# Transposes of the normalised tokens, and all that follows them, one half-slot later in each turn

## The edit

Three tables of positions are changed, and nothing else. On TensorE the transposes of the first two feature chunks go from half-slot 19 to 20, those of the third from 20 to 21, the query tiles from 21 to 22. ScalarE's and VectorE's steps on them move by one as well. The normalisation, GpSimd's steps, the stacking DMAs and the first `smax` on new queries keep their places in their lists. `lo 2` is the low part of the third chunk.

```diff
 PE_AT = {"turn 2": -5, "turn 3": -1, "by feature 1": 5, "turn 4": 5, "by feature 2": 7, "project 0": 13,
-         "project 1": 13, "features 01": 19, "features 2": 20, "tile A": 21, "tile B": 21, "tile C": 21}
-ACT_AT = {"round 0": 9, "round 1": 5, "round 2": 6, "features 0": 19, "features 1": 19, "features 2": 19,
-          "tile A": 21, "tile B": 21, "tile C": 21}
+         "project 1": 13, "features 01": 20, "features 2": 21, "tile A": 22, "tile B": 22, "tile C": 22}
+ACT_AT = {"round 0": 9, "round 1": 5, "round 2": 6, "features 0": 20, "features 1": 20, "features 2": 20,
+          "tile A": 22, "tile B": 22, "tile C": 22}
 DVE_AT = {"inverse": -10, "scale 2": -5, "scale 3": -1, "scale 4": 5, "split 1": 5, "split 2": 8, "residual 0": 13,
-          "stats 0": 13, "residual 1": 13, "stats 1": 14, "normalize": 17, "hi 0": 20, "hi 1": 20, "hi 2": 20,
-          "lo 2": 21, "tile A": 21, "tile B": 21, "tile C": 21}
+          "stats 0": 13, "residual 1": 13, "stats 1": 14, "normalize": 17, "hi 0": 21, "hi 1": 21, "hi 2": 21,
+          "lo 2": 22, "tile A": 22, "tile B": 22, "tile C": 22}
```

## The program it belongs to

```python
        h1 = _ln(x, n1_g, n1_b)
        x = _attn(h1, h1, q1, k1, v1, o1_w, o1_b, heads) + x
        h2 = _ln(x, n2_g, n2_b)
        x = _attn(h2, context, q2, k2, v2, o2_w, o2_b, heads) + x
        h3 = _ln(x, n3_g, n3_b)
        proj = h3 @ ff_w1 + ff_b1
        a, g = jnp.split(proj, 2, axis=-1)
        ff = a * jax.nn.gelu(g, approximate=False) @ ff_w2 + ff_b2
        return ff + x
```

## The kernel as it stood

| | before |
|---|---|
| time, median of 3 runs | 266.37 us (265.89 to 267.01) |
| the profiled execution's own time | 265.49 us |
| its span, slowest core | 263.4 us (cores 258.9 to 263.4) |
| TensorE matmul busy | 231.8 us, 88% |
| VectorE busy | 171.1 us, 65% |
| ScalarE busy | 151.6 us, 58% |
| GpSimd busy | 106.9 us, 41% |
| TensorE's share of the chain that ended last | 77% |

### Its profile

One profiled execution on the slowest core, in us unless ns is written; L12 is line 12 of the kernel. 1 busy time (PEld: TensorE's weight loads), 2 busy tenths in 40 slices (PEclk: granted clock), 3 DMA queues, 4 the chain that ended last, 5 costly groups with the idle time before them and its releaser, 6 DMA issues.

```text
span 263.4 us, 6573 instructions; the slowest of 8 cores (258.9 to 263.4 us)
## 1 busy us (share of the span) xinstructions
PE 231.8 (88%) x1895; PEld 170.5 (65%) x1895; DVE 171.1 (65%) x327; ACT 151.6 (58%) x301; POOL 106.9 (41%) x115
## 2 busy tenths in 40 slices
PE   0096999899999989999989999978998997999995
PEld 0084867556556647555557655644675997999994
DVE  6775356968889887878796788899401468331212
ACT  8365323758877576777656778645668455213221
POOL 7445598000001134501422999695010349432322
PEclk9997999869999999999799999997999999999999
DMA  5999760400020014340003554203050000010001
GB/s 142 257 339 327 261 235 16 106 3 21 25 70 2 3 28 150 118 115 33 1 24 100 174 149 135 86 23 125 24 164 5 0 2 1 0 52 0 4 1 50
DMA packets 12697, 22.21 MB, mean 84 GB/s; under 512 B 3656, under 2 KB 7192, under 8 KB 12664
## 3 DMA queue, kind: packets, MB, share of 16 engines
q1 hardware_dynamic: 11848, 19.57, 24.3%
q0 software_dynamic: 816, 2.23, 2.6%
HBM read 12.08 MB, written 1.74 MB: 52 GB/s over the span
## 4 chain that ended last, share of the span: by engine, by line
PE 77%; DVE 8%; issue 6%; DMA 3%; ACT 3%; POOL 1%; DVEq 0%; SPq 0%; ACTq 0%; POOLq 0%
PE ps L547 16%; PE ps L579 14%; PE ps L678 12%; PE ps L313 12%; PE ps L560 9%; PE ps L735 7%; DMA craw<-ctx_t 3%; DVE nm L983 2%; PE ps L592 2%; PE ps L518 2%; PE ps L600 1%; PE ps L496 1%; PE ps L503 1%; PE ps L608 1%; DVE h L963 1%
## 5 line engine op out<-in xcount | busy, mean ns | idle before, releaser
L983 DVE TENSOR_REDUCE nm<-ps 128x1 f32<-128x512 f32 x160 | 101.5, 682 | 18.8 <-PE ps L547 18.3
L810 ACT ACTIVATE pr<-ps 128x512 f32<-128x512 f32 x160 | 87.0, 597 | 33.1 <-PE ps L560 31.5
L547 PE MATMUL ps<-ks,qs 63*128 63x512 f32 x160 | 64.7, 468 | 3.4 <-DVE nm L983 2.5
L560 PE MATMUL ps<-qs,ks 64*128 64x256 f32 x320 | 66.6, 318 | 0.6 <-ACT pr L810 0.5
L560 PEld LDWEIGHTS ps<-qs,ks 64*128 64x128 f32 x320 | 45.8, 193 | 6.6 <-issue 5.3
L547 PEld LDWEIGHTS ps<-ks,qs 63*128 63x128 f32 x160 | 27.9, 192 | 28.3 <-issue 27.1
L579 PE MATMUL ps<-pr,v 128*17 128x256 f32 x640 | 44.7, 400 | 0.7 <-ACT pr L810 0.7
L678 PE MATMUL ps<-h,wah 128*128 128x256 f32 x200 | 37.6, 281 | 0.4 <-ACT gate L898 0.4
L678 PEld LDWEIGHTS ps<-h,wah 128*128 128x128 f32 x200 | 30.3, 188 | 1.4 <-issue 0.8
L1194 POOL TENSOR_TENSOR ot<-ot,rsb 128x256 f32<-128x256 f32 x4 | 3.0, 738 | 57.2 <-DMA rsb<-inverses 57.2
L1261 POOL TENSOR_TENSOR u<-u 128x256 fp32r<-128x256 f32 x20 | 17.7, 902 | 19.6 <-ACT u L906 19.5
(11 more groups left out here) (126 smaller groups left out, 345.4 us busy)
## 6 DMA issues: line engine op xcount, KB each, us to landing
war<-wa SPq DMA_DIRECT2D x6, 640.0 KB, 4.3
wbr<-wb SPq DMA_DIRECT2D x2, 800.0 KB, 5.0
outs<-onraw SPq DMA_DIRECT2D x8, 128.0 KB, 2.3
qs<-sq POOLq DMA_DIRECT2D x8, 128.0 KB, 2.5
wqk1r<-wqk SPq DMA_DIRECT2D x3, 320.0 KB, 10.3
qs<-sq SPq DMA_DIRECT2D x7, 128.0 KB, 2.4
ks<-sq_v SPq DMA_DIRECT2D x3, 256.0 KB, 5.3
ks<-sq_pr SPq DMA_DIRECT2D x3, 256.0 KB, 3.2
```

What stands on the lines that cost most here:

```text
L547: nc.tensor.matmul(ps[:, turn_bank("smax", i, qt), :], qs[rows_of(h, STACK), h // 2, toks], keys_of(p)[0][rows_of(h, STACK), h // 2, :], s ...
L560: ins = nc.tensor.matmul(ps[:, scores_bank(i, pair), (kt % 2) * HALF:(kt % 2) * HALF + HALF], keys_of(p)[0][rows_of(h, ROWS), h // 2, kt * ...
L810: nc.scalar.activation(pr_pairs[pair][:, i % ring, :, :].rearrange("p k n -> p (k n)"), ps[:, scores_bank(i, pair), :], ACT.Exp, scale=SCA ...
L983: nc.vector.tensor_reduce(nm[:, G % 2, qt, row:row + 1], ps[:, turn_bank("smax", i, qt), :], AX_X, ALU.max, negate=True).then_inc(smax_use ...
```

## Measured

Change in run time: +3.1%.

The changed kernel takes 273.92 us (median of 4 runs, 273.34 to 274.33) against 266.28 us beside it: a ratio of 1.031, 95% interval 1.026 to 1.036. That is 7.6 us more, where 0.3 us less was forecast. The ratios leave out every execution in which the cores of one die run longer than those of the other at a lower clock; medians and ranges keep them.

A forecast was written before the change was run, and what follows sets the result against it. The prediction took TensorE to bound the kernel where the change acts; the first two turns at -0.2 to +0.3 us each and the third at about -0.4 summed to about -0.3 us, giving 266.1 us, between 265.0 and 267.3.

The forecast's parts named there:

- Each turn can win back about 0.44 us: TensorE's standstill before the transposes: half a slot of work goes first, 0.44 us per turn, at most 1.3 over three.
- The first two turns give between -0.2 and +0.3 us each: First two turns: the gain before the transposes is given back by later tiles and waits, netting -0.2 to +0.3 us each.
- The term for the late low part of the third chunk: Query tiles, first two turns: low part delayed by its transposes standing behind 16 output products, 0.1 to 0.3 us per turn.
- TensorE already waits for this DMA, or within 0.3 us of it: First smax product on new queries: 0.22 us idle read as waiting for the first stacking DMA, or within 0.3 us.
- The third turn keeps about -0.4 us: Third turn: no query tiles and features needed late, so its gain of about 0.4 us stays.
- The way to the other side: First two turns: stacked queries over 0.7 us late in both, ending at about 267.9 us; slower by over 0.5%: chance 0.14.

## Review

### Why the prediction was wrong

**The main cause.** The time is set by the clock that TensorE is granted, in a place where the forecast had no term: the sum for the third turn held only work moved ahead of a wait, and put the clock at nothing without a reason. In the third turn TensorE is half idle for 3 to 5 us and its clock falls from 2.4 to 1.2 GHz. Before the change it was back after 3.4 or 6.8 us on each of the eight cores profiled. With the change it stays low for 23.9 us on 7 of 16 profiled cores. By the spans, 34 of 96 core executions on two occasions, about every third, were such, and such a core takes 271.6 us where the others take 263.3 (medians). Low for 17.1 us more (23.9 - 6.8), with TensorE busy all the while at half rate, is 8.5 us of lost work, and the cores differ by 8.3. A program on eight cores ends with its slowest, and all 12 executions had at least one such core. Two interventions on the changed kernel show that this is the cause: with one GpSimd subtraction put behind the normalisation, so that the standstill shrinks, the clock didn't fall there on any profiled core and the kernel took 264.1 us; with four smax products done twice after the fall, the clock fell but was back after at most 6.8 us on all eight profiled cores, and the kernel took 266.5 us.

**Why the change does that.** Two things play together. The first is the order of the third turn. With its transposes one half-slot later, the smax product and the scores of half-slot 20 stand ahead of them instead of behind, and all seven falls 0.45 to 0.85 us before the transposes lasted 23.9 us. In the old order, falls 0.81, 0.73, 0.40 and 0.36 us before them were all over in 6.8 us. In the traces of the changed kernel the last smax product starts 5.3 to 5.7 us behind the first transpose; where the clock came back early it did so by 5.8 us behind it, otherwise not before 23.0. With the smax products done twice the last starts as late as 6.3 us, and the clock came back as late as 6.0. The end of the smax products is not the whole rule, though: with the first two turns moved alone, three cores got the clock back at 7.0 to 7.3 us, when their last smax product had started at 6.0 to 6.2.

The second is the place of the fall. The move in the first two turns alone gives no slow core (0 of 80, 266.0 us), that in the third alone 5 of 176 (266.1 and 265.7 us), both together 34 of 96. The first two turns became 0.49 and 1.01 us longer, which shifts the third turn against the places where the clock falls. It is shown that the third turn's order is needed, and that the move in the first two turns makes slow cores much more frequent. That the shift works through these 1.5 us, and that it is the one half-slot of products that is lacking behind the fall, is argued from the places of the falls; no profiled core of the kernel with the third turn moved alone had the long stretch. What brings the clock back, and why after just 23.9 us, was not isolated.

**"Each turn can win back about 0.44 us" before the transposes: wrong.** The step counted the half-slot of work that now goes ahead of them, but not what the later place makes the transposes wait for. The banks of the small products go round, and the transposes took over the bank of a smax product whose maxima VectorE reduces only behind the normalisation. They waited 2.1 us in the three turns on one core, where they had waited 1.8, and that with 0.44 us more work ahead of them in each. The order of the banks can be counted off in the code of the diff.

**"The first two turns give between -0.2 and +0.3 us each": wrong.** They took 0.49 and 1.01 us more. The term for the late low part of the third chunk, 0.1 to 0.3 us, was of the right kind: the tiles waited 0.50 us for it in each turn.

**"TensorE already waits for this DMA, or within 0.3 us of it": wrong.** The step read the first smax product on the new queries as held by the stacking DMA that GpSimd issues first. In the second turn on core 5 that DMA had landed at 147.01 us before the change, 1.25 us ahead of the product's start at 148.26. With the change it landed at 146.08, 0.63 us ahead of 146.71, and the product had the same 0.22 us of idle. So a little over a microsecond was to spare, and nothing was waited for.

**"The third turn keeps about -0.4 us": wrong, and this is the step that failed the forecast.** The turn became longer even where the clock came back early, and on every third core the long stretch came on top. Where the clock was low for 6.8 us in either, half-slots 16 to 26 of that phase took 13.63 to 13.94 us before and 14.34 to 14.36 with the move (medians 13.80 and 14.35). The three turns together are 0.49 + 1.01 + 0.55 = 2.05 us longer, and the cores without the long stretch take 263.3 us against 261.0 (medians).

**The way to the other side was put at 267.9 us, by late queries.** With the first two turns moved alone the kernel took 266.0 us, 0.9 above the one beside it. Even that rival held only the small part. The fall itself stood in the records of before: every core's row of the granted clock had a dip in the third turn, and core 5 was at 0.78 over the 7.6 us behind the transposes (the third figure from the right):

```profile
179.40:187.00 7.60, 7.32 (x58) 3.89 (x58) 6.95 (x13) 5.08 (x11) 3.31 (x4) 0.78 0.40 127
```

It had no place in the sum, though the change moved work across the very standstill behind which the clock falls.

### What to carry to other kernels

Where the row of the granted clock has a dip, the products just ahead of and behind it are part of its price: before moving work across a standstill of TensorE, ask what is left behind it to bring the clock back, and whether the standstill can be taken away instead. With several cores, look at the spread of their spans and clocks and at several executions: what strikes one core in three is paid nearly every time by a program that ends with its slowest, and a median can hide what strikes more rarely: with the third turn moved alone it was 266.1 us, with three of ten executions at 271.9 to 273.7. And where small products take turns at banks, moving one hands it another's bank: count off whose release it now waits for.

### What the runs showed of the hardware

- At 1.2 GHz TensorE was busy 2.00 of 2.00 us over 20 us without being granted 2.4 GHz, doing 9 to 18 products in 2 us (changed kernel, core 0). With four smax products done twice behind the fall, it came back after at most 6.8 us on all eight profiled cores.
- A core's place of the fall isn't the program's alone: in one execution of the changed kernel the eight cores had it from 1.51 us before the transposes to 0.26 us before them.
- The standstill comes from VectorE, whose maxima are late. In the kernel before, core 5, its negation of 2 numbers a row (line 949) lies over a GpSimd subtraction of 2.92 us that began 0.3 us earlier:

```profile
173.65 2.92 POOL L1230 TENSOR_TENSOR wal<-war,wah 128x1280 fp32r<-128x1280 f32 x1
173.94 2.65 DVE L949 TENSOR_SCALAR stat<-mv 128x2 f32<-128x2 f32 x1
```

  With the subtraction put later in the changed kernel, core 0, the same instruction:

```profile
171.82 0.17 DVE L949 TENSOR_SCALAR stat<-mv 128x2 f32<-128x2 f32 x1
```

  2.65 us against 0.17. The Trainium skill, "SBUF — State Buffer", section "SBUF: two separate sides", has one pair of ports shared by GpSimd and by those VectorE operations that read two inputs from SBUF or run in a mode with two ports; whichever starts first holds the pair for its whole instruction. The 2.65 us, which end with the subtraction (176.59 and 176.57), agree; no run here shows the mode of the negation.
